# Attention's score chunks issued in pairs on TensorE, with the PV products and w2 matmuls of both slots behind them

## The edit

TensorE's program of the attention part steps through the slots by twos. It issues the score chunks of both slots, then the PV products of both, then the fills of both. The tables, the order inside each kind of work, the waits of each piece, and the programs of the other engines stay as they are.

```diff
@@ pe_prog @@
             J = 4 * nch(n)
-            for j in range(J + 1):
-                if j < J:
-                    pe_chunk(pe, n, j)
-                for p, ci in pv_slot(n).get(j, ()):
-                    pe_pvp(pe, n, p, ci)
+            for j in range(0, J + 1, 2):
+                slots = [q for q in (j, j + 1) if q <= J]
+                for q in slots:
+                    if q < J:
+                        pe_chunk(pe, n, q)
+                for q in slots:
+                    for p, ci in pv_slot(n).get(q, ()):
+                        pe_pvp(pe, n, p, ci)
                 if s >= 0:
-                    pe_fill(pe, s, e[j], e[j + 1])
+                    pe_fill(pe, s, e[j], e[slots[-1] + 1])
             pe_wop(pe, s, n, e)
```

## The computation

```python
# layer l of the ffn branch (8 heads of 64, window 512), for l in 0, 1
q, k, v = split(shift_token(x) @ wqkv)
q, k = rotary_xpos(l2norm(q) * qs, l2norm(k) * ks)
sim = einsum('bhwid,bhwjd->bhwij', q * 8, [k of window w-1, k of window w])
attn = softmax(where(outside the band of 512, -big, sim))
x = x + einsum('bhwij,bhwjd->bhwid', attn, v) @ wo
h = layernorm(shift_token(x)) @ w1
a, g = split(h)
x = x + (a * gelu(g)) @ w2
# x = x0 + banded_linear_attention(xn) * silu(ffn branch)
```

## The kernel as it stood

| what | value |
|---|---|
| median of 3 runs | 3162.63 us (3157.98 to 3406.85) |
| the profiled execution's own time | 3160.94 us |
| its span on the slowest core (core 4) | 3159.4 us |
| spans of the 8 cores | 3144.1 to 3159.4 us |
| granted TensorE clock, mean of each core | 0.981 to 0.983 |
| TensorE matmuls busy | 2952.0 us (93%) |
| VectorE busy | 1495.0 us (47%) |
| ScalarE busy | 1515.8 us (48%) |
| GpSimd busy | 427.9 us (14%) |
| score matmuls (L777) | 960 records, 118.3 us |
| PV matmuls (L796) | 951 records, 166.1 us |
| w2 matmuls (L816) | 2737 records, 643.9 us |
| exponentials (L1080) | 312 of them, 1077 ns each in the mean |

### One profiled run, no edit

One profiled execution on the slowest core, in us unless ns is written; L12 is line 12 of the kernel. 1 busy time (PEld: TensorE's weight loads), 2 busy tenths in 40 slices (PEclk: granted clock), 3 DMA queues, 4 the chain that ended last, 5 costly groups with the idle time before them and its releaser, 6 DMA issues.

```text
span 3159.4 us, 47126 instructions; the slowest of 8 cores (3144.1 to 3159.4 us)
## 1 busy us (share of the span) xinstructions
PE 2952.0 (93%) x15110; PEld 1375.5 (44%) x15403; DVE 1495.0 (47%) x2509; ACT 1515.8 (48%) x2147; POOL 427.9 (14%) x553
## 2 busy tenths in 40 slices
PE   3588999999999999999999999999999999999996
PEld 1233444444444444444444444444444444455553
DVE  4443545454544444354535353544454444216666
ACT  3445444454645353534354535444444444137777
POOL 4030211112020302020202020201111110000000
PEclk8699999999999999999999999999999999999998
DMA  5789784938485765644333333343434343634443
GB/s 133 140 178 217 195 200 132 219 123 202 142 168 176 161 191 132 163 137 158 116 129 132 126 135 133 128 138 123 137 117 151 104 154 113 222 94 141 154 142 119
DMA packets 152189, 471.95 MB, mean 149 GB/s; under 512 B 47280, under 2 KB 55600, under 8 KB 144432
## 3 DMA queue, kind: packets, MB, share of 16 engines
q1 hardware_dynamic: 135584, 401.33, 39.0%
q0 software_dynamic: 12336, 52.90, 11.7%
q10 hardware_dynamic: 4032, 14.68, 1.6%
HBM read 470.43 MB, written 72.35 MB: 172 GB/s over the span
## 4 chain that ended last, share of the span: by engine, by line
PE 76%; DMA 7%; issue 6%; ACT 5%; DVE 5%; POOL 1%; another core or an unknown queue 0%; DVEq 0%; ACTq 0%; SPq 0%; POOLq 0%
PE ps L708 33%; PE ps L816 17%; PE ps L733 9%; PE ps L796 4%; PE ps L829 4%; DMA w1sl<-w1s 2%; PE ps L777 2%; ACT pT L1080 2%; PE ps L934 2%; DMA w1sl<-w 2%; PE ps L975 1%; DMA w1s<-w1sl 1%; DMA w2sl<-w 1%; ACT sn L1181 1%; PE ps L912 1%
## 5 line engine op out<-in xcount | busy, mean ns | idle before, releaser
L708 PE MATMUL ps<-h2n,w1sl 128*128 128x512 bf16 x5383 | 1236.8, 380 | 43.8 <-DMA w1sl<-w1s 12.4
L708 PEld LDWEIGHTS ps<-h2n,w1sl 128*128 128x128 bf16 x5504 | 531.6, 98 | 656.6 <-issue 52.2
L816 PE MATMUL ps<-ffn,w2sl 128*128 128x512 bf16 x2737 | 643.9, 380 | 15.7 <-DMA w2sl<-w 9.9
L1271 DVE SCALAR_TENSOR_TENSOR ffn<-ps,c_cols,gel 128x512 bf16<-128x512 f32 x336 | 252.2, 751 | 687.8 <-PE ps L708 504.4
L1062 ACT ACTIVATE gel<-ps,c_cols 128x512 bf16<-128x512 f32 x336 | 230.7, 687 | 452.2 <-PE ps L708 447.8
L816 PEld LDWEIGHTS ps<-ffn,w2sl 128*128 128x128 bf16 x2816 | 267.2, 98 | 334.8 <-issue 37.4
L1080 ACT ACTIVATE pT<-ps,negm 128x1024 bf16<-128x1024 f32 (+3 forms) x312 | 317.8, 1077 | 25.2 <-PE ps L777 24.5
L636 POOL TENSOR_TENSOR t<-qc,tab 128x512 f32<-128x512 bf16 x128 | 163.2, 1275 | 899.7 <-ACT qc L993 717.2
L990 ACT ACTIVATE sqb<-ps 128x512 bf16<-128x512 f32 x128 | 76.3, 596 | 285.5 <-PE ps L733 271.6
L733 PE MATMUL ps<-W,yl 128*128 128x512 bf16 x738 | 193.1, 383 | 2.8 <-DVE yh L1443 2.1
L733 PE MATMUL ps<-W,yh 128*128 128x512 bf16 x736 | 192.0, 381 | 0.7
(11 more groups left out here) (154 smaller groups left out, 2865.1 us busy)
## 6 DMA issues: line engine op xcount, KB each, us to landing
w1sl<-w1s SPq DMA_DIRECT2D x330, 512.0 KB, 4.7
w2sl<-w2s SPq DMA_DIRECT2D x120, 704.0 KB, 5.2
W<-wqks SPq DMA_DIRECT2D x45, 1024.0 KB, 9.6
x<-x SPq DMA_DIRECT2D x32, 512.0 KB, 3.6
out<-x SPq DMA_DIRECT2D x32, 512.0 KB, 2.9
xr<-x ACTq DMA_DIRECT2D x28, 512.0 KB, 7.1
w1sl<-w POOLq DMA_DIRECT2D x22, 512.0 KB, 11.0
w1s<-w1sl SPq DMA_DIRECT2D x22, 512.0 KB, 10.6
```

The source lines that it names most:

```text
L708: mm = pe.matmul(out=PS[:, 2 * (k % 2) + ga, :], lhsT=w1sl[K % 4][:, kc, ga * 128:(ga + 1) * 128], rhs=h2n[:, kc, :], start=(kc == 0), sto ...
L816: mm = pe.matmul(out=PS[:, c % 2, :], lhsT=w2sl[C % 3][:, fk, :], rhs=ffn[:, fk, :], start=(fk == 0), stop=(fk == PAIRS - 1))
L1271: dve.scalar_tensor_tensor(out=ffn[:, k, :], in0=PS[:, 2 * (k % 2) + 1, :], scalar=b1_c(s // NW, 1, k), in1=gel[k % 2][:], op0=ALU.add, op ...
```

## On the chip

New time over old: 1.0303, so slower.

The changed kernel takes 3258.4 and 3258.7 us, against 3162.6 us (median) before. The ratio is 1.0303, with a 95% interval of 1.0255 to 1.0351: 3% slower, about 96 us.

What follows compares the result with a forecast made beforehand. TensorE was taken to bound the attention part. A net loss of 4.9 us a step, 69 us over 14 steps, less 1.5 us for layer 2's first window, took 3163 to 3230 us, range 3205 to 3252.

Steps and rivals of the forecast that it cites:

- Issuing two chunks together saves one change to the 64-row form and back, 0.22 us.: Paired score chunks in 5-chunk steps: nine of ten pairs save about 0.22 us each, 2.0 us a step.
- Slots 8 and 9 lose 2.3 us, slots 18 and 19 about 2.0 us.: 5-chunk steps: PV starts no earlier, and 11 fills formerly inside its wait follow it; 2.3 and about 2.0 us net.
- The other pairs lose 0.6 us a step net, from waits of 1.05 us at chunks 15 and 17.: 5-chunk steps: chunks 15 and 17 must wait at once for earlier exponentials, 1.05 us each, netting about 0.6 us.
- The first window of layer 2, a step of 4 chunks a head pair, keeps its fills ahead of such waits and gains 1.5 us.: Layer 2's first window: fills still stand ahead of such waits, so it gains about 1.5 us, subtracted from the sum.
- The sum has no term for the clock.: The forecast's 4.9 us per 5-chunk step counted saved switches, late fills and exponential waits, with no clock term.
- Later waits may absorb the late fills.: Strongest opposing case: later waits, as for weights, absorb late fills; only saved switches remain, 30 us, giving 3133 us.

## Looking back

### Why the prediction was right about the direction and wrong about the size

The prediction was 3230 us with a range of 3205 to 3252; the measured time is 3258.4 to 3258.7 us. The direction and the main place of the loss were right. What failed are steps of the sum: it had no term for a lowered clock (17.6 us in the mean of the cores); it took the 4-chunk step of layer 2 for a gain of 1.5 us, where it lost 3.0; and it put the 5-chunk steps at 69 us, where their waits cost 82.

The main cause of the loss is that in the slots 8, 9 and 18, 19 of each 5-chunk step the second score chunk was moved ahead of the 11 fills, w2 matmuls that had run there without a wait. (A slot is one score chunk on TensorE with the PV products and fills listed behind it; a chunk is numbered as its slot.) It waits for an exponential that ScalarE runs only after the denominator of the head pair before. TensorE runs in order, so it stands there 2.0 and 2.3 us in each of 14 steps, while those fills come later. With only these pairs (and slots 6, 7 of the 4-chunk steps) put back in the old order the kernel took 3177 to 3187 us, ratio 1.0052; with only these pairs made it took 3233 to 3239 us, ratio 1.0235; the whole change has 1.0303.

Point by point:

- *Issuing two chunks together saves one change to the 64-row form and back, 0.22 us.* Right where no wait follows: from chunk 10 to chunk 12 TensorE took 2.17 us before and 1.95 after (step 11, core 2; after, 2027.16 to 2029.11). The Trainium skill's "TensorEngine Tiling (Array Packing)", Key Properties, states that a change of tiling mode drains the engine; the trace agrees in that each such change and back costs TensorE time, 0.22 us. That it would be used up by waits wherever a chunk's exponential is not ready was also right.
- *Slots 8 and 9 lose 2.3 us, slots 18 and 19 about 2.0 us.* Measured 2.26 and 2.49. That the fills no longer cover a wait there was right. Which wait counts was less so: the forecast put first the PV product's wait for the output of the head pair before, and second chunk 9's wait for its exponential. With the fills put ahead of the PV products, behind both chunks, a step gained only 0.6 us, so the chunk's wait was the one that counted and not the PV products' wait for the output.
- *The other pairs lose 0.6 us a step net, from waits of 1.05 us at chunks 15 and 17.* They lose 1.12: 0.68 in slots 2 to 7 and 0.44 in slots 10 to 17. TensorE idles only 0.1 and 0.2 us ahead of chunks 15 and 17, but also 0.61, 0.35 and 0.46 us ahead of chunks 3, 7 and 13, to which the forecast gave no wait. With the two late pairs a step lost 5.87 us (40.51 against 34.64) instead of 4.9: 82 us over 14 steps instead of 69.
- *The first window of layer 2, a step of 4 chunks a head pair, keeps its fills ahead of such waits and gains 1.5 us.* Wrong. Its slots 6 and 7 have the same form: chunk 7 needs the exponential of chunk 5, which runs behind the denominator, and the 11 fills of slot 6 had covered that. The forecast gave no wait to this chunk. The step lost 3.0 us.
- *The sum has no term for the clock.* This is the largest error. It took the idle time as its whole price. Behind the waits of slots 8, 9 and of slots 18, 19 the granted clock often fell to 0.50, and with one such fall the attention took 42.20 us instead of 40.51. Attention grew by 652.0 - 549.2 = 102.8 us; 82.2 (14 steps at 5.87) and 3.0 of it are the waits at full clock, so 17.6 us are left for the clock. The 74 falls that the 8 cores had from step 2 on, at 1.69 us each, are 15.6 us a core of it. The run that kept TensorE busy in the waits without shortening them gave 17.5 us of attention back (634.5 us) and took 3244.8 us; the mean span of the cores fell by 19.4 us, from 3252.3 to 3233.0. The Trainium skill's "TensorE: Matmul & The Clock Gate", What's actually happening, has it that the throttled state is the default "and activity releases the throttle"; the two levels of the trace, 0.50 and 1.00, and the run with extra matmuls agree.
- *Later waits may absorb the late fills.* They did so by a few microseconds only: the 8 cores' mean span grew from 3153.4 to 3252.3 us, 98.9 us, 3.9 less than the attention did.

The terms in order: 67.5 us forecast (69 less 1.5), 13.2 more from the waits of the 5-chunk steps (82.2 against 69), 4.5 from the 4-chunk step, 17.6 from the clock, less 3.9 absorbed, make the 98.9 us of the mean of the cores.

### What to carry to other kernels

On an engine that runs in order, filler work is worth something only if it stands ahead of the instruction that waits; grouping like work moves the second of the group ahead of it, so each member's wait has to be checked against what the producing engine has queued before it (here a denominator of 1.9 us in front of the exponential). The gain of grouping, 0.22 us a pair, is small against one such wait of 2 us. When TensorE gets new idle time in the middle of dense work, add a term for the clock behind it, and check for it in the granted clock by stretch.

### What was not expected of the hardware

In one step a wait of 2.04 us, followed by the four matmuls of one chunk and another 0.29 us of idle time, was enough to bring the granted clock to 0.50, though TensorE had been 97% busy over the 490 us before (core 2, 1360 to 1850 us). Steps with the same waits differed in it: 65 of 112 attentions after the change, none of 112 before, none with unused matmuls in the waits. The length of the one wait does not settle it: with only slots 8, 9 and 18, 19 (6, 7 in 4-chunk steps) paired, waits of at least 2.15 and 2.13 us stood in every 5-chunk step from step 2 on, but the clock fell in 8 of the 56 attentions of steps 9 to 15, against 35 of 56 with all slots paired, which adds short waits in the other pairs. Why is open. One fall cost 1.7 us, nearly as much as the wait itself. And with the fills of slots 8, 9 and 18, 19 put ahead of the PV products, a saving of 12.8 us in the mean attention showed in the mean span of the cores, 12.6 us less, but not in the slowest core's time: the time outside attention differed by up to 32 us from core to core, and the slowest core had the longest.
